# Loading a matrix in eight runs a row in place of four

**Profile.** One profiled execution on the slowest core, in us unless ns is written; L12 is line 12 of the kernel. 1 busy time (PEld: TensorE's weight loads), 2 busy tenths in 40 slices (PEclk: granted clock), 3 DMA queues, 4 the chain that ended last, 5 costly groups with the idle time before them and its releaser, 6 DMA issues.

```text
span 757.3 us, 9949 instructions
## 1 busy us (share of the span) xinstructions
PE 643.5 (85%) x3456; PEld 275.5 (36%) x3472; DVE 577.1 (76%) x1266; ACT 319.2 (42%) x380; POOL 148.2 (20%) x130
## 2 busy tenths in 40 slices
PE   4679687899989999699999998991799999998770
PEld 4324233334434444244444433550422232322230
DVE  0749999988888888786754584748688888889777
ACT  0100000016677545456523565740555555555452
POOL 0000000000000000000000000000288878876640
PEclk9989999799999999799999989995899999999995
DMA  8999993089973997717599999000008459544001
GB/s 294 402 404 403 405 405 149 4 298 404 408 290 132 409 409 262 262 47 305 190 405 407 404 410 414 25 1 6 1 1 335 179 209 361 197 182 162 1 0 48
DMA packets 67952, 182.29 MB, mean 241 GB/s; under 512 B 4539, under 2 KB 18811, under 8 KB 67835
## 3 DMA queue, kind: packets, MB, share of 16 engines
q1 hardware_dynamic: 51772, 170.12, 57.9%
q10 hardware_dynamic: 16128, 11.51, 4.6%
HBM read 169.26 MB, written 12.35 MB: 240 GB/s over the span
## 4 chain that ended last, share of the span: by engine, by line
PE 37%; DVE 33%; DMA 11%; ACT 8%; issue 6%; ACTq 2%; POOL 1%; SPq 1%; DVEq 0%; POOLq 0%
DVE banks L1282 12%; PE banks L812 10%; PE banks L640 7%; DVE work L1332 6%; DMA slots<-a_blocks 5%; PE banks L854 4%; PE banks L855 4%; PE banks L767 4%; ACT work L964 4%; ACT cst L964 3%; DMA codes<-work 3%; DMA slots<-codes 2%; PE banks L775 2%; ACTq L967 2%; DVE slots L1644 2%
## 5 line engine op out<-in xcount | busy, mean ns | idle before, releaser
L640 PE MATMUL banks<-slots,work 128*64 128x384 f32 (+1 forms) x1664 | 320.6, 538 | 34.4 <-POOLq L588 20.3
L611 POOL TENSOR_TENSOR slots<-slots 128x512 f32<-128x512 f32 (+1 forms) x126 | 148.0, 1203 | 583.7 <-DVE slots L1644 583.3
L640 PEld LDWEIGHTS banks<-slots,work 128*64 128x64 f32 x1664 | 118.7, 142 | 200.4 <-issue 172.2
L1332 DVE SCALAR_TENSOR_TENSOR work<-slots,work 128x384 uint8<-128x384 f32 (+1 forms) x205 | 121.0, 590 | 23.1 <-ACT cst L964 5.0
L1083 ACT ACTIVATE slots<-banks,cols 128x1024 f32<-128x1024 f32 (+1 forms) x91 | 95.7, 1054 | 88.5 <-PE banks L855 71.6
L1282 DVE SCALAR_TENSOR_TENSOR banks<-slots,banks 128x768 f32<-128x768 f32 (+1 forms) x96 | 98.7, 1028 | 3.3
L812 PE MATMUL banks<-slots,work 128*64 128x512 f32 (+1 forms) x364 | 93.3, 593 | 1.4 <-POOL slots L611 1.4
L964 ACT ACTIVATE work<-work,cols 128x768 uint8<-128x768 uint8 (+1 forms) x60 | 60.2, 1003 | 40.7 <-DVE work L1332 25.8
L1644 DVE SCALAR_TENSOR_TENSOR slots<-slots,banks 128x1024 f32<-128x1024 f32 (+1 forms) x63 | 71.3, 1139 | 6.3 <-ACT slots L1083 5.5
L945 ACT COPY work<-banks 128x384 f32<-128x384 f32 (+1 forms) x32 | 16.2, 506 | 141.9 <-PE banks L640 135.2
L855 PE MATMUL banks<-slots 80*128 80x512 bf16 (+1 forms) x182 | 66.2, 367 | 2.1 <-issue 1.1
(11 more groups left out here) (184 smaller groups left out, 530.7 us busy)
## 6 DMA issues: line engine op xcount, KB each, us to landing
slots<-a_blocks SPq DMA_DIRECT2D x73, 1664.0 KB, 19.7
slots<-a_blocks SPq DMA_DIRECT2D x4, 6656.0 KB, 19.9
slots<-codes SPq DMA_DIRECT2D x6, 672.0 KB, 16.6
codes<-work ACTq DMA_DIRECT2D x41, 96.0 KB, 5.9
slots<-codes SPq DMA_DIRECT2D x6, 624.0 KB, 13.7
codes<-cst ACTq DMA_DIRECT2D x37, 96.0 KB, 6.3
slots<-a_blocks SPq DMA_DIRECT2D x1, 3328.0 KB, 11.7
codes<-work ACTq DMA_DIRECT2D x19, 128.0 KB, 1.7
```

The costliest lines, as they stand in the source:

```text
L611: pool.tensor_tensor(s, s, a6(t % 2, 2 * h + u, cnt), ALU.mult).then_inc(mul_p, 1)
L640: last = pe.matmul(banks[side * D:(side + 1) * D, c % 2, 0:cnt * P], operand[:, order[at], :], a_slot[:, s0:s0 + cnt, order[at], :], start ...
L1332: dve.scalar_tensor_tensor(split(counts[pair % 3][:, u * w:(u + 1) * w], cnt), a_slot[:, s0:s0 + cnt, NB - 1 - (2 * i + u), :], 0.0, split ...
```

**Timings so far.**

- time before, median of 3: 761.12 us
- profiled execution: its own time, span: 759.15 us, 757.3 us
- PE, DVE, ACT, POOL busy: 643.5, 577.1, 319.2, 148.2 us
- mean DMA rate over the span: 241 GB/s
- chain that ended last, by engine: PE 37%, DVE 33%, DMA 11%, ACT 8%, issue 6%

**Task.**

```python
# 1: T1 = adj @ x ; T2 = 2*adj@T1 - x ; T3 = 2*adj@T2 - T1 ; x@w0 + T1@w1 + T2@w2 + T3@w3 + bias
# 2: tanh([x, t] @ W1 + b1) @ W2 + b2 + adj @ XB - rowsum(adj) * XB,   XB = x @ B.T
# 3: w @ (x @ weight) + bias, w = mask * 0.5**(k - pos): decay by rank among the nonzeros of a row,
#    for the last 100 of them (rank is a running sum of adj != 0 along the row)
# 4: agg_i = sum_j adj_ij / deg_i * logmap(x_i, x_j); expmap(0, agg @ weight + bias)
x = layernorm(x + layer(x, adj))   # each of the four
```

**Patch.** RUNS becomes 8 in place of 4. The host lays the matrix out accordingly, and the same number of DMA instructions moves the same bytes to the same places in SBUF.

```diff
-RUNS = 4
+RUNS = 8
 ...
 a_runs = slots[:, :].rearrange("p (s q w) -> p s q w", s=HB, q=RUNS)
 a_rows = a_blocks.rearrange("b q p w -> b p q w")
 ...
 sp.dma_start(a_runs[:, s], a_rows[h * HB + s]).then_inc(ld[s], 16)
 ...
 a_blocks = np.ascontiguousarray(adj.reshape(P, NB, P, NB).transpose(1, 2, 3, 0)).reshape(NB, P, RUNS, -1)
 a_blocks = np.ascontiguousarray(a_blocks.transpose(0, 2, 1, 3))
```

**Effect.** Run time went up by 0.6%.

With eight runs a row the kernel takes 764.82 us (median of 20 runs, 760.44 to 768.81), against 760.49 us for the kernel before (20 runs beside them): a ratio of 1.006, 95% interval 1.0041 to 1.0078. The profiled execution took 768.14 us, with a span of 766.3 us. They are read for the place of a loss, not for its size.

The account below looks back on a forecast made before the run. It took the full load queue (404 GB/s, share 1.03) to bound the kernel wherever blocks are awaited. Waits of 2.4 to 6 us and stores of 1 to 2 us were summed as +1 to +5 us: 763.5 us, range 756 to 771.

Parts of the forecast that it names:

- the sum of +1 to +5 us: Whole kernel: 2.4 to 6 us from waits for blocks and 1 to 2 us from delayed stores of codes, netted.
- the 120 us of waiting: Three stretches said to be paced by block arrivals, about 45, 20 and 55 us; 2 to 5% of them is 2.4 to 6 us.
- The step that a smaller packet costs time of its own: Matrix loads: about 7 ns a packet besides its bytes, so halved packets cost 5% more; 2 to 3% as likely.
- The step from packet time to waiting: Wherever the kernel waits for blocks, the full load queue makes it pay the added packet cost, 2 to 5%.
- 45 us at the start: Start of the kernel: about 45 us said to be paced by block arrivals, priced at 2 to 5%.
- 20 us from 297 us: From 297 us on: some 20 us said to be paced by block arrivals, priced at 2 to 5%.
- 55 us from 370 us: From 370 us on: some 55 us said to be paced by arrivals, the chain on block loads, priced at 2 to 5%.
- The way to the other side: Stores of codes: packets cost nothing and stores land in half the time, giving 756 us; faster had chance 0.20.

**Why the prediction was right in direction and size, and where its steps failed.**

It forecast 763.5 us, 2.4 us above the 761.12 us that it went from, and gave "slower" by more than 0.5% the highest chance (0.42); measured were 764.82 against 760.49 us, +0.6% (0.41 to 0.78%). The main cause of the loss: rows of 1664 bytes lose throughput beside the stores of codes, 395 against 407 GB/s (both queues together) from 180 to 220 us, and TensorE waits longer for the last block of a chunk (5.4 against 2.9 us near 222 us, 10.4 against 7.5 near 315; with four runs in the loads there and eight in all others the waits were 3.4 and 7.7). With eight runs only in the 39 loads from about 150 to 425 us, most of them beside the stores, the kernel took 2.9 us more (ratio 1.0022 to 1.0057); with eight runs in all other loads it took no more (0.997 to 1.0003). That the sum of +1 to +5 us held this size is in good part luck: of the 120 us of waiting that it priced, 100 paid nothing that the runs show, and most of the loss came where it priced nothing.

- The step that a smaller packet costs time of its own held in the packets' own times, and its size too: 4.2 ns an added packet, where a line through the two queues' packet times gave 7 and half of that was called as likely.
- The step from packet time to waiting failed. The prediction priced 2 to 5% on every stretch where blocks are awaited: 45 us at the start, 20 us from 297 us, 55 us from 370 us. At the start the rate was 402 against 404 GB/s, and the matmuls behind TensorE's longest wait there began at 41.83 us after and 41.91 before. From 380 to 400 us the rate was 400 against 403, and pass three's start moved no more than the matmuls behind the wait near 315 us had (8.65 and 9.31 us). Those 55 us were misread, too: of them only the first 19.73 us of the chain before are a block load, and from 380 to 420 us TensorE was busy for 39.87 of 40 us, so it was not paced by arrivals. Only the 20 us from 297 us paid: between the kernel with eight runs in the 39 loads only and the one with eight runs in all others the wait there grew by 1.2 us (8.88 against 7.67), near the 0.4 to 1 us that 2 to 5% had called for. While loads run alone the DMA share is 1.05 in place of 1.03, so packet times overlap, and the added time is read as nearly hidden by that.
- The stretch where the loss began, 160 to 225 us, was not in the sum. The chain of before lay on ScalarE there, and TensorE's wait of 2.90 us beside it was passed over. With eight runs in the 39 loads the matmuls behind that wait began 2.4 us later than with eight runs elsewhere (226.33 and 223.92 us), half of the 4.8 us by which the two lie apart behind the wait near 315 us. The wait lay so near the chain that four runs there sufficed to put it on: in the profile with eight runs elsewhere only, a load already leads into it.
- What such a wait costs beyond itself was not counted: after 5.37 us of it the granted clock was 0.50, the 1.2 GHz level, and 16 matmuls took 5.39 us in place of 2.80. The Trainium skill's page "TensorE: Matmul & The Clock Gate", Part 1, describes an idle TensorE falling to half rate; the trace agrees. Not all of this is the change: with four runs in these loads the same matmuls took 4.41 us behind a wait of 3.38, so some 1.0 us of it goes with the eight runs.
- The way to the other side, stores landing sooner, exists at about a third of its assumed size: 96 KB land in 4.9 us in place of 5.9, and 4.7 with 832-byte packets, so not in half the time. The Trainium skill's page "DMA: Bandwidth & Descriptors", section "Queues, rings and completion order", says that each DMA engine takes turns between its queues by packets of several descriptors; the trace agrees in direction, with these numbers. A gain in the kernel's time did not show; in the profile after, what led there was the load.

That the stores are needed for the loss rests on the kernels whose stores moved one row in place of 128: with eight against four runs 402 against 404 GB/s in the same loads, and 753.45 against 753.27 us. Open stays why rows of 1664 bytes lose 3% beside stores and half a per cent alone. Open too are some 2 us: the kernel with eight runs in the 39 loads and the one with eight runs elsewhere together account for 2.2 of the 4.3 us (+2.9 and -0.7), a gap that the intervals of the three comparisons can still hold. The profiles have another 2 us near 45 and 165 us, but there TensorE's matmuls ran at a lower granted clock, and that appears with either layout.

**What to carry to other kernels.**

Price a change of packet size by the stretch: read the GB/s where the queue runs alone and where a second queue runs beside it, for the same packet time can cost half a per cent in the one and three in the other. When transfers get slower, look also at waits that lie just off the chain; a few microseconds, whatever their cause, put them on it. Splitting a layout by stage, with two copies of the input, shows in two runs which stretch pays.

**What the runs showed of the hardware.**

- The rate falls unevenly with the length of a row: alone, 404 GB/s with 3328 bytes, 402 with 1664, 355 with 832. Beside stores the total of both queues was 407, 395 and 374: at 832 bytes it was higher with the stores than without. The Trainium skill's page "DMA: Bandwidth & Descriptors", section "Specifications", puts the size from which a transfer runs at line rate at 512 bytes; here 832 bytes lost 12%, so the measurement decides.
- Twice as many packets in a load lengthen SyncE's median issue from 1.7 to 4.1 us, and no cost of that was seen: with one-row stores the issue took 3.9 against 0.9 us and the times were equal (753.45 and 753.27 us).
